# A gather kernel's first aggregation: two fetched units in every group, and the row numbers made by VectorE

## The chip, the cores and the metric

The kernel runs on one core of a Trainium2 chip. The metric is the device time of one execution in microseconds, as the median of several runs. The engines are called as in the profile: PE (TensorE, matrix products), DVE (VectorE), ACT (ScalarE), POOL (GpSimd) and SP (SyncE, which only issues transfers here).

## The reference

Two graph layers with a normalisation before each. There are N = 12,500 nodes with 64 features and E = 200,000 edges (`src` to `dst`), sorted by `dst`. The change touches the first of the two sums over edges in the first layer.

```python
def _sage_conv(x, src, dst, Wl, Wr, b):
    agg = jax.ops.segment_sum(x[src], dst, num_segments=N)
    cnt = jax.ops.segment_sum(jnp.ones((src.shape[0],), x.dtype), dst, num_segments=N)
    mean = agg / jnp.maximum(cnt, 1.0)[:, None]
    return mean @ Wl.T + b + x @ Wr.T
...
h = jnp.maximum(_layernorm(x, axis=-1), 0.0)
# first layer: two aggregations
h1 = jax.nn.relu(_sage_conv(h, src, dst, W1l, W1r, b1))
x = x + _sage_conv(h1, src, dst, W2l, W2r, b2)
# second layer: a message per edge from both ends and the edge's own features, averaged over src
...
```

## The kernel before, in words

The node table is split into three bf16 parts per feature, and lies both in SBUF (`k.parts`) and in HBM (`k.parts_table`). The 200,000 edges go through in 53 blocks of 3,840 (`NB`, `BE`). Within a block the edges are put into slots by the window of 256 nodes that holds their source: 49 windows with 128 slots each. A window's 128 slots are called a unit here, and seven units (`GU`) are a group, so a block has seven groups (`NG`).

An aggregation (`conv`) brings each unit's source rows to the slots and sums them by destination. There are two ways to bring the rows:

- Expanding, on PE: DVE compares the slots' source numbers with the node numbers (`hot_t`, line 1127), PE multiplies this one-hot matrix by the window's rows (line 975), two products a unit, and ACT copies the result out of PSUM (line 1061).
- Fetching, on POOL: an indirect DMA reads the 128 rows of a unit from HBM into `got` (line 949). It needs the row numbers of the slots in `index`.

In both ways PE then multiplies the rows by a second one-hot matrix (`hot_d`, a comparison on DVE in `same_number`, line 148) and sums them in PSUM (line 992). `fetched` says how many units of each group are fetched, always the last ones: before the change 1, 2, 1, 2, 1, 2, 1, which is ten units a block. The other units of a group are expanded in three steps (`steps`) of at most two units.

The function runs twice. The first time (`sorting` true) it also sorts the following blocks' edges into slots, so that DVE, PE and ACT carry the operations of `Sorting` between the groups: `member`, `planes`, `ranks`, `rank`, `rank_quads` and `slot_hot` on DVE. In that run POOL makes the row numbers itself, once a block, in `number_rows`: the slots' sources plus the first row of each unit's window (line 935), then a cast to unsigned integers (line 937). In the second run the sources are all known, DVE adds them once for all blocks, and ACT casts them block by block; there the node numbers that `hot_d` is compared with come from PSUM (`nodes_ps`).

The order of work is written out by hand: each engine has a list of operations for a block, split into `first` and `second`, and semaphores hold the engines to each other. `got` has one buffer a group. A gather of a block therefore waits until PE has summed the same group of the block before (`reduced`), and PE waits for `got_landed` ahead of a group's fetched units.

Of the kernel before, what the change touches and what calls it, by code (L numbers as in the profile page):

```python
# [5 lines left out]
P = 128  # L6
# [6 lines left out]
NB = -(-E // BE)  # L13
# [12 lines left out]
GU = 7  # L26
NG = SRC_WINDOWS // GU
# [4 lines left out]
FETCHED = 2  # L32
# [19 lines left out]
ALU = mybir.AluOpType  # L52
# [42 lines left out]
def pair(make, s, *a):  # L95
    return several(2, make, s, *a)


def wait_alone(eng, sem, value):


    if not isinstance(value, int):
        value = eng.to_reg(value)
    eng.wait_ge(sem, 1)
    eng.wait_ge(sem, value)
# [8 lines left out]
MANY = 1 << 20  # L114
# [19 lines left out]
def wide(v, n, shape):  # L134

    return v.unsqueeze(n).to_broadcast(shape)
# [7 lines left out]
def same_number(dve, hot, nodes, number, g):  # L144


    shape = [P, GU, SW // QUAD, QUAD]
    return dve.tensor_tensor(hot[:].rearrange("p u (n q) -> p u n q", q=QUAD), wide(quads(nodes), 1, shape),  # L148
                             wide(number[:, GU * g:GU * (g + 1), :], 2, shape), ALU.is_equal)
# [679 lines left out]
def conv(nc, k, name, sorting):  # L829

    with ExitStack() as own:
        o = Own(nc, own, name)
        cols = D1 if sorting else D
        fetched = [1 + g % 2 for g in range(NG)]
        steps = [[(u, min(u + 2, GU - n)) for u in range(0, GU - n, 2)] for n in fetched]
        ns = len(steps[0])
        bs, cut, banks, bufs, most = NG * ns, 8, 2 if sorting else 3, 3, (GU - min(fetched)) * P
# [1 line left out]
        s = Sorting(k, o) if sorting else None  # L839
# [10 lines left out]
        wide_cols = PARTS * D + (1 if sorting else 0)  # L850
        rows_ps, sums = several(banks, o.psum, "rows_ps", [P, 512]), pair(o.psum, "sums", [P, 512])
        got, index = [o.tmp(f"got{g}", [P, n, PARTS * D + 2], BF16) for g, n in enumerate(fetched)], pair(o.tmp, "index", [P, NG, FETCHED], U32)
        got_landed, done = k.got_landed, 0 if sorting else NB
        index_made, rows_numbered = o.sems("index_made", "rows_numbered")
        if sorting:
            row_no = o.tmp("row_no", [P, NG, FETCHED])
        else:
            row_of = o.tmp("row_of", [P, NB, NG, FETCHED])
            nodes_kept = o.sem("nodes_kept")
            nodes_ps = o.psum("nodes_ps", [P, 512])  # L860
        moved_ps = s.slot_ps[:, 256:512] if sorting else o.psum("moved_ps", [P, 512])[:, 256:512]
        landed = several(NG, o.sem, "landed")
        begun, hot_t_made, hot_d_made, expanded, copied, reduced, summed, dst_ready, moved, added = o.sems(
            "begun", "hot_t_made", "hot_d_made", "expanded", "copied", "reduced", "summed", "dst_ready", "moved", "added")
# [26 lines left out]
        def sorts(b, lag):  # L891

            return sorting and (not isinstance(b, int) or 0 <= b + lag < NB)
# [26 lines left out]
        @block.gpsimd  # L920
        def _(pool):
            pool.memset(k.acc[:], 0.0).then_inc(begun, 1)
            if sorting:
                pool.tensor_copy(s.tile_rows[:], wide(k.ident_b[0:BT, 0:BT], 2, [BT, BT, P])).then_inc(s.tables_made, 1)
            else:
                pool.memset(zero[:], 0.0).then_inc(zero_made, 1)

            def number_rows(b, h, n):

                if n >= 2:  # L930

                    wait_alone(pool, reduced, NG * (b - 1))
                wait_alone(pool, s.slots_taken, b + 1)
                units = k.slot_src[:, bass.ds(b, 1), :].rearrange("p b (g u) -> p (b g) u", u=GU)[:, :, GU - FETCHED:GU]
                pool.tensor_tensor(row_no[:], units, k.first_row[:], ALU.add).then_inc(rows_numbered, 1)
                wait_alone(pool, rows_numbered, b + 1)
                pool.tensor_copy(index[h][:], row_no[:]).then_inc(index_made, 1)

            def fetch(b, h, n):
                if sorting:  # L940
                    number_rows(b, h, n)
                wait_alone(pool, index_made, b + 1)
                for g in range(NG):
                    if n >= 1:

                        wait_alone(pool, reduced, NG * (b - 1) + g + 1)
                    for f in range(fetched[g]):
                        at = FETCHED - fetched[g] + f
                        pool.indirect_dma_start(got[g][:, f, 0:PARTS * D], None, k.parts_table, bass.IndirectOffsetOnAxis(ap=index[h][:, g, at:at + 1], axis=0)).then_inc(got_landed[g], 16)  # L949

            if sorting:

                pool.wait_ge(begun, 2)
            for b in range(2):
                fetch(b, b, b)
            with pool.Fori(1, NB // 2) as i:
                for h in range(2):
                    fetch(2 * i + h, h, MANY)
            fetch(NB - 1, (NB - 1) % 2, MANY)
            if not sorting:  # L960
                pool.tensor_tensor(k.x[:], k.x[:], wide(k.conv_b[1][:], 1, [P, WINDOWS, D]), ALU.add)

        @block.tensor
        def _(pe):
# [14 lines left out]
            def reduce(b, h, n, i):  # L979
                g, (u0, u1) = i // ns, steps[i // ns][i % ns]  # L980
                if i % ns == 0:
                    pe.wait_ge(hot_d_made, NG * b + g + 1)
                if i == 0 and n >= 2:

                    pe.wait_ge(summed, b - 1)
                here = [(u, rows[i % bufs][:, u - u0, 0:wide_cols]) for u in range(u0, u1)]
                if i % ns == ns - 1 and fetched[g]:
                    pe.wait_ge(got_landed[g], 16 * fetched[g] * (done + b + 1))
                    here += [(GU - fetched[g] + f, got[g][:, f, 0:wide_cols]) for f in range(fetched[g])]
                for u, row in here:  # L990
                    for v in range(2):
                        mm = pe.matmul(sums[h][:, v * wide_cols:(v + 1) * wide_cols], hot_d[home[g]][:, u, v * P:(v + 1) * P], row,  # L992
                                       start=(i == 0 and u == 0 and v == 0), stop=(i == bs - 1 and u == GU - 1), skip_group_check=True)
                if i % ns == ns - 1:
                    mm.then_inc(reduced, 1)
# [118 lines left out]
        def _(dve):  # L1114
# [4 lines left out]
            def make_hot(b, h, n, g):  # L1119
# [13 lines left out]
                    dve.wait_ge(reduced, number + 1 - since[g])  # L1133
                same_number(dve, hot_d[hot], k.nodes_b[:] if sorting else nodes_ps[:, 0:SW // 2].bitcast(BF16), dst_of[h], g).then_inc(hot_d_made, 1)

            def take(b, h, n):

                dve.wait_ge(reduced, NG * b + NG)
                dve.tensor_scalar(moved_to[:], k.iota[:], k.shift_to[:, bass.ds(b, 1)], None, ALU.is_equal)
                both = sums[h][:, 0:2 * wide_cols].rearrange("p (v d) -> p v d", v=2)  # L1140
                if sorting:
                    dve.tensor_copy(block_sum[:, :, D:D1], both[:, :, PARTS * D:])
                dve.tensor_reduce(block_sum[:, :, 0:D], both[:, :, 0:PARTS * D].rearrange("p v (i d) -> p v d i", i=PARTS), AX, ALU.add).then_inc(summed, 1)

            def add(b, n):
                at = dve.value_load(k.block_row[0:1, bass.ds(b, 1)], min_val=0, max_val=WINDOWS - 1)
                dve.wait_ge(moved, b + 1)
                if n >= 1:

                    dve.wait_ge(added, b)  # L1150
                part = k.acc[:, bass.ds(at, 3), 0:cols]
                dve.tensor_tensor(part, part, moved_ps[:, 0:3 * cols].rearrange("p (v d) -> p v d", v=3), ALU.add).then_inc(added, 1)
# [14 lines left out]
            def second(b, h, n):  # L1167
                m = n if n == MANY else n + 2
                for g in range(3, NG):
                    if n >= 0:  # L1170
                        make_hot(b, h, n, g)
                    if g in (3, 4) and sorts(b, 2):
                        s.plane(dve, b + 2, h, m, g - 3)
                    if g == 4 and n >= 1:
                        add(b - 1, n if n == MANY else n - 1)
                    if g == 5 and sorts(b, 2):
                        s.choose(dve, b + 2, m)
                    if g == 6 and sorts(b, 2):
                        s.sum_chosen(dve, b + 2, m)
                    if g == 5 and sorting and isinstance(b, int) and b == NB - 2:  # L1180
                        s.put_places(dve)
                if not isinstance(b, int) or b + 1 in range(NB):
                    make_hot(b + 1, 1 - h, n if n == MANY else n + 1, 0)
                if sorts(b, 2):
                    s.spread_rank(dve, b + 2)
                    for j in range(PIECES - 1):
                        s.slots(dve, b + 2, m, j)

            dve.wait_ge(begun, 2)
            if not sorting:  # L1190
                link(dve, dve.tensor_copy(nodes_ps[:, 0:SW // 2], k.nodes_b[:].bitcast(F32)), nodes_kept, 1)
                units = k.slot_src[:].rearrange("p b (g u) -> p b g u", u=GU)[:, :, :, GU - FETCHED:GU]
# [649 lines left out]
```

## Time and profile before

| | |
|---|---|
| time, median of 3 runs | 4525.87 us (4482.08 to 4534.72) |
| profiled execution | 4435.44 us |
| its span, first to last instruction | 4433.7 us |
| mean granted clock of TensorE | 0.932 |
| busy: PE, DVE, POOL, ACT | 3730.8, 3798.9, 3054.4, 1928.4 us |

The span holds a setup, the first aggregation (its gathers start at 144 us and its `hot_d` comparisons end at 1284 us), the second aggregation (until about 2180 us) and the sums over the second layer's edges. Engines are busy together, so the shares do not add up. A row of the timeline gives the start in us, the duration in us, engine, line, operation, what is written and read, the count of instructions taken together, and in square brackets the idle time of the engine before it with what ended it. A POOL row for a gather is the time in which POOL makes the transfer's descriptors; the transfer itself runs on.

### The profile page before, as it was taken

How to read it: one execution, taken by the hardware profiler on the slowest of the kernel's cores; microseconds unless marked ns; L12 is line 12 of the kernel's file. 1: busy time of each engine (PE TensorE's matmuls, PEld its weight loads, DVE VectorE, ACT ScalarE, POOL GpSimd, SP SyncE). 2: the span in 40 equal slices, each digit the busy share in tenths (PEclk: the TensorE clock that was granted, in tenths of full speed). 3: DMA queues.
4: the chain of work that ended last, by engine and by line, in shares of the span. 5: the costliest groups of instructions: out<-in, count | busy, mean ns of one | idle time of the engine just before them, and what ended most of it. 6: DMA issues, size and time to landing. Idle time of an engine off the chain costs nothing. (4 is left out here: it accounts for less than half of the span.)

```text
span 4433.7 us, 173716 instructions
## 1 busy us (share of the span) xinstructions
PE 3730.8 (84%) x65081; PEld 3585.6 (81%) x65081; DVE 3798.9 (86%) x6745; ACT 1928.4 (43%) x4426; POOL 3054.4 (69%) x2761
## 2 busy tenths in 40 slices
PE   4799999999978999999567888888888788887776
PEld 3688888888878999999567778888888788887776
DVE  7799999999987888888858888889888888888887
ACT  3455555555545666666343232223222232332322
POOL 1688888888735666666527777777777777777770
PEclk9899999999998999999778988899998999998999
DMA  5233333333325545455235555555555555555542
GB/s 104 68 83 81 84 85 83 83 83 82 84 68 162 118 118 119 117 119 118 47 97 175 175 163 162 162 164 173 175 175 158 160 165 168 175 175 173 161 148 61
DMA packets 480865, 561.81 MB, mean 127 GB/s; under 512 B 180370, under 2 KB 437249, under 8 KB 480246
## 3 DMA queue, kind: packets, MB, share of 16 engines
q1 hardware_dynamic: 394998, 451.65, 35.9%
q0 software_dynamic: 84032, 103.47, 10.0%
q8 instruction: 365, 5.98, 0.5%
q10 hardware_dynamic: 1426, 0.35, 0.0%
q14 instruction: 44, 0.36, 0.0%
HBM read 478.31 MB, written 76.83 MB: 125 GB/s over the span
## 5 line engine op out<-in xcount | busy, mean ns | idle before, releaser
L1332 POOL DMA_INDIRECT sorted_edges<-edge_rows,edge_index x1566 | 1552.4, 991 | 561.5 <-issue 462.8
L949 POOL DMA_INDIRECT conv_got<-parts_table,conv_index x1060 | 1323.6, 1249 | 470.2 <-issue 234.6
L1061 ACT CAST conv_rows<-conv_rows_ps 128x384 bf16<-128x384 f32 x2226 | 1020.4, 458 | 685.2 <-PE conv_rows_ps L975 666.7
L975 PE MATMUL conv_rows_ps<-parts,conv_hot_t 128*128 128x192 bf16 x8268 | 1052.5, 247 | 82.1 <-DVE conv_hot_t L1127 82.1
L992 PE MATMUL conv_sums<-conv_rows,conv_hot_d 128*128 128x193 bf16 (+1 forms) x8268 | 1055.5, 247 | 1.3 <-DMA conv_got<-parts_table,conv_index 1.3
L1393 PE MATMUL edge_sums<-edge_parts,edge_hot 128*128 128x64 bf16 (+1 forms) x15582 | 603.5, 201 | 332.1 <-DVE acc L1553 332.1
L1393 PEld LDWEIGHTS edge_sums<-edge_parts,edge_hot 128*128 128x128 bf16 x15582 | 562.5, 103 | 346.7 <-DVE acc L1553 291.7
L975 PEld LDWEIGHTS conv_rows_ps<-parts,conv_hot_t 128*128 128x128 bf16 x8268 | 698.1, 98 | 105.0 <-issue 55.0
L992 PEld LDWEIGHTS conv_sums<-conv_rows,conv_hot_d 128*128 128x128 bf16 x8268 | 722.2, 98 | 2.9 <-DMA conv_got<-parts_table,conv_index 2.1
L1378 PE MATMUL edge_a_ps<-parts,edge_hot_t 128*128 128x64 bf16 x15582 | 573.8, 200 | 30.9 <-issue 20.4
L1127 DVE TENSOR_SCALAR conv_hot_t<-conv_slot_row,node_of 128x768 bf16<-128x768 bf16 (+1 forms) x1484 | 553.9, 414 | 30.0 <-PE conv_rows_ps L975 26.4
L1378 PEld LDWEIGHTS edge_a_ps<-parts,edge_hot_t 128*128 128x128 bf16 x15582 | 536.1, 103 | 34.4 <-issue 23.7
L148 DVE TENSOR_TENSOR conv_hot_d<-conv_nodes_ps,conv_dst_of 128x1792 bf16<-128x1792 bf16 x371 | 402.6, 1085 | 91.1 <-PE conv_sums L992 90.8
L148 DVE TENSOR_TENSOR conv_hot_d<-nodes_b,conv_dst_of 128x1792 bf16<-128x1792 bf16 x371 | 400.8, 1080 | 57.4 <-PE conv_sums L992 57.4
L1553 DVE TENSOR_TENSOR acc<-acc,edge_sums 128x455 f32<-128x455 f32 x742 | 428.1, 617 | 1.4 <-PE edge_sums L1393 1.4
L1442 ACT CAST edge_parts<-edge_a_ps 128x448 bf16<-128x448 f32 x371 | 199.9, 539 | 521.9 <-DVE edge_a_ps L1533 501.0
L1361 PE MATMUL edge_rows_ps<-edge_attr_w,edge_attr_t 128*128 128x64 f32 x3132 | 399.7, 280 | 2.0 <-issue 2.0
L148 DVE TENSOR_TENSOR edge_hot<-edge_nodes_ps,edge_src_of 128x1792 bf16<-128x1792 bf16 x371 | 399.4, 1077 | 0.0
L1361 PEld LDWEIGHTS edge_rows_ps<-edge_attr_w,edge_attr_t 128*128 128x128 f32 x3132 | 393.0, 201 | 5.7 <-issue 5.4
L1438 ACT ACTIVATE edge_parts<-edge_a_ps 128x448 bf16<-128x448 f32 x371 | 205.3, 553 | 402.1 <-DVE edge_a_ps L1529 390.2
L1533 DVE SCALAR_TENSOR_TENSOR edge_a_ps<-edge_a_ps,edge_parts 128x448 f32<-128x448 f32 x371 | 230.9, 622 | 143.1 <-ACT edge_parts L1438 142.8
L1431 ACT COPY edge_rows<-edge_rows_ps 128x384 f32<-128x384 f32 x261 | 125.4, 480 | 505.9 <-DMA sorted_edges<-edge_rows,edge_index 473.9
(183 smaller groups left out, 4496.0 us busy)
## 6 DMA issues: line engine op xcount, KB each, us to landing
edge_slot_row<-slot_rows SPq DMA_DIRECT2D x371, 224.0 KB
edge_edges<-sorted_edges SPq DMA_DIRECT2D x371, 224.0 KB
conv_slot_row<-slot_rows SPq DMA_DIRECT2D x424, 192.0 KB, 3.1
conv_slot_row<-slot_rows SPq DMA_DIRECT2D x318, 160.0 KB
edge_dst_row<-dst_rows SPq DMA_DIRECT2D x261, 192.0 KB
edge_attr<-in_edge_attr SPq DMA_DIRECT2D x260, 192.0 KB
sorted_edges<-edge_rows,edge_index POOLq DMA_INDIRECT x1566
conv_got<-parts_table,conv_index POOLq DMA_INDIRECT x1060
```

The lines of the kernel that those rows point to most:

```text
L148: return dve.tensor_tensor(hot[:].rearrange("p u (n q) -> p u n q", q=QUAD), wide(quads(nodes), 1, shape), wide(number[:, GU * g:GU * (g + ...
L949: pool.indirect_dma_start(got[g][:, f, 0:PARTS * D], None, k.parts_table, bass.IndirectOffsetOnAxis(ap=index[h][:, g, at:at + 1], axis=0)) ...
L975: mm = pe.matmul(rows_ps[(bs * h + i) % banks][:, at:at + PARTS * D], hot_t[home[g]][:, v, u * P:(u + 1) * P], k.parts[:, 2 * (GU * g + u) ...
L992: mm = pe.matmul(sums[h][:, v * wide_cols:(v + 1) * wide_cols], hot_d[home[g]][:, u, v * P:(v + 1) * P], row, start=(i == 0 and u == 0 and ...
L1061: act.copy(rows[i % bufs][:, 0:n, 0:PARTS * D], rows_ps[(bs * h + i) % banks][:, 0:n * PARTS * D].rearrange("p (u d) -> p u d", u=n)).then ...
L1127: last = dve.tensor_scalar(hot_t[hot][:, v, 0:n_cols], slot_row[lane[g]][:, 0:n_cols], k.node_of[:, v:v + 1], None, ALU.is_equal)
L1332: pool.indirect_dma_start(k.sorted, bass.IndirectOffsetOnAxis(ap=index[h][0:used, at:at + 1], axis=0), rows[j][0:used, t, :], None).then_i ...
L1361: pe.matmul(rows_ps[to][:, t, :], attr_t[to][:, t // 2, :], k.edge_attr_w[:, t % 2, :], start=(t == 0), stop=False, skip_group_check=True)
L1378: mm = pe.matmul(a_ps[at][:, u, :], hot_t[at][:, v, u * P:(u + 1) * P], k.parts[:, 2 * (GU * j + u) + v, i, :], start=(v == 0 and i == 0), ...
L1393: mm = pe.matmul(to[:, 0:n], hot[at][:, u, v * P:(v + 1) * P], parts[at][:, u, i, 0:n], start=(i == 0), stop=(i == PARTS - 1), skip_group_ ...
L1533: dve.scalar_tensor_tensor(a_ps[at][:, 0:GU, :], a_ps[at][:, 0:GU, :], 0.0, parts[at][:, :, 0, 0:D], ALU.max, ALU.subtract).then_inc(left_ ...
L1553: dve.tensor_tensor(part, part, sums[half][:, 0:GU * D1].rearrange("p (w d) -> p w d", d=D1), ALU.add).then_inc(added, 1)
```

## The change

In the first aggregation every group fetches two units, 14 a block for ten, and expands five for five or six. The row numbers are made by DVE in one operation that adds and writes unsigned integers, behind the comparisons of group 3 (groups count from 0) of the block before, and POOL's two operations are gone. The number at which PE takes a gather of the second aggregation as landed is changed to match. The second aggregation keeps its ten units.

```diff
     with ExitStack() as own:
         o = Own(nc, own, name)
         cols = D1 if sorting else D
-        fetched = [1 + g % 2 for g in range(NG)]
+        fetched = [2] * NG if sorting else [1 + g % 2 for g in range(NG)]
         steps = [[(u, min(u + 2, GU - n)) for u in range(0, GU - n, 2)] for n in fetched]
...
-        got_landed, done = k.got_landed, 0 if sorting else NB
+        got_landed, done = k.got_landed, 0 if sorting else 16 * FETCHED * NB
         index_made, rows_numbered = o.sems("index_made", "rows_numbered")
-        if sorting:
-            row_no = o.tmp("row_no", [P, NG, FETCHED])
-        else:
+        if not sorting:
...
-            def number_rows(b, h, n):
-
-                if n >= 2:
-
-                    wait_alone(pool, reduced, NG * (b - 1))
-                wait_alone(pool, s.slots_taken, b + 1)
-                units = k.slot_src[:, bass.ds(b, 1), :].rearrange("p b (g u) -> p (b g) u", u=GU)[:, :, GU - FETCHED:GU]
-                pool.tensor_tensor(row_no[:], units, k.first_row[:], ALU.add).then_inc(rows_numbered, 1)
-                wait_alone(pool, rows_numbered, b + 1)
-                pool.tensor_copy(index[h][:], row_no[:]).then_inc(index_made, 1)
-
             def fetch(b, h, n):
-                if sorting:
-                    number_rows(b, h, n)
                 wait_alone(pool, index_made, b + 1)
...
-                    pe.wait_ge(got_landed[g], 16 * fetched[g] * (done + b + 1))
+                    pe.wait_ge(got_landed[g], done + 16 * fetched[g] * (b + 1))
...
+            def number_rows(b, h, n):
+
+                if n >= 2:
+
+                    dve.wait_ge(reduced, NG * (b - 1))
+                dve.wait_ge(s.slots_taken, b + 1)
+                units = k.slot_src[:, bass.ds(b, 1), :].rearrange("p b (g u) -> p (b g) u", u=GU)[:, :, GU - FETCHED:GU]
+                dve.tensor_tensor(index[h][:], units, k.first_row[:], ALU.add).then_inc(index_made, 1)
+
...
                     if g in (3, 4) and sorts(b, 2):
                         s.plane(dve, b + 2, h, m, g - 3)
+                    if g == 3 and sorts(b, 1):
+                        number_rows(b + 1, 1 - h, n if n == MANY else n + 1)
```

POOL's order in the loop over blocks, before the change, from the end of one block's gathers to the next block's third group (`conv_got` are the fetched rows, `REGISTER_ALU` rows belong to semaphore waits):

```order
L935 ISA [waits conv1_slots_taken]
L935 TENSOR_TENSOR conv_row_no<-slot_src,first_row 128x14
L937 CAST conv_index<-conv_row_no 128x14 [waits conv1_rows_numbered]
L103 REGISTER_ALU [waits conv1_index_made]
L949 DMA conv_got<-parts_table,conv_index 128x192 [waits conv1_reduced]
L103 REGISTER_ALU
L949 DMA conv_got<-parts_table,conv_index 128x192 [waits conv1_reduced]
L949 DMA conv_got<-parts_table,conv_index 128x192
L103 REGISTER_ALU
L949 DMA conv_got<-parts_table,conv_index 128x192 [waits conv1_reduced]
```

The same place with the change:

```order
L103 ISA [waits conv1_index_made]
L934 DMA conv_got<-parts_table,conv_index 128x192 [waits conv1_reduced]
L934 DMA conv_got<-parts_table,conv_index 128x192
L103 REGISTER_ALU
L934 DMA conv_got<-parts_table,conv_index 128x192 [waits conv1_reduced]
L934 DMA conv_got<-parts_table,conv_index 128x192
L103 REGISTER_ALU
L934 DMA conv_got<-parts_table,conv_index 128x192 [waits conv1_reduced]
L934 DMA conv_got<-parts_table,conv_index 128x192
```

The two numbering rows are gone, and each group has two gathers behind one wait.

DVE's order at groups 3 and 4 before the change (`conv_hot_t` and `conv_hot_d` are the two one-hot matrices, `conv_planes` belongs to the sorting of a later block):

```order
L1127 TENSOR_SCALAR conv_hot_t<-conv_slot_row,node_of 128x640
L148 TENSOR_TENSOR conv_hot_d<-nodes_b,conv_dst_of 128x1792 [waits conv1_reduced]
L666 TENSOR_TENSOR conv_planes<-conv_member,conv_number 128x30x52 [waits conv1_member_made,conv1_scattered]
L1125 ISA [waits conv1_landed4]
L1127 TENSOR_SCALAR conv_hot_t<-conv_slot_row,node_of 128x768 [waits conv1_expanded]
```

And with the change:

```order
L1112 TENSOR_SCALAR conv_hot_t<-conv_slot_row,node_of 128x640
L148 TENSOR_TENSOR conv_hot_d<-nodes_b,conv_dst_of 128x1792 [waits conv1_reduced]
L666 TENSOR_TENSOR conv_planes<-conv_member,conv_number 128x30x52 [waits conv1_member_made,conv1_scattered]
L1128 ISA [waits conv1_slots_taken,conv1_reduced]
L1128 TENSOR_TENSOR conv_index<-slot_src,first_row 128x14
L1110 ISA [waits conv1_landed4]
L1112 TENSOR_SCALAR conv_hot_t<-conv_slot_row,node_of 128x640 [waits conv1_expanded]
```

The two rows of line 1128 are new; the `hot_t` of group 4 behind them compares 640 columns for 768.

## Rows read from the trace of the kernel before

**Rows 1.** Busy time by engine, 700 to 1000 us: us and instructions, then clock, DMA share.

```profile
700.00:1000.00 300.00, 281.47 (x3836) 255.15 (x3834) 283.57 (x476) 171.14 (x449) 246.73 (x169) 1.00 0.34 83
```

**Rows 2.** Waits, 700 to 1000 us: who for whom, us in total, times, longest.

```profile
DVE conv_hot_d L148 <- PE conv_sums L992: 15.0, 14, 1.1
PE conv_rows_ps L975 <- DVE conv_hot_t L1127: 12.9, 14, 0.9
```

**Rows 3.** POOL's instructions by line, 700 to 1000 us: busy us, mean ns, idle before.

```profile
L949 POOL DMA_INDIRECT conv_got<-parts_table,conv_index x141 | 216.4, 1535 | 52.1 <-issue 29.9 <-POOL conv_index L937 13.7 <-PE conv_sums L992 8.5
```

**Rows 4.** The same view of the second aggregation, 1500 to 1800 us.

```profile
L949 POOL DMA_INDIRECT conv_got<-parts_table,conv_index x201 | 196.5, 978 | 104.7 <-ACT conv_index L1076 46.3 <-issue 46.2 <-PE conv_sums L992 12.2
```

**Rows 5.** Timeline of POOL, one block of the first aggregation: start, duration, operation.

```profile
720.57 2.42 POOL L949 DMA_INDIRECT conv_got<-parts_table,conv_index  x1 [0.91 <-POOL conv_index L937]
723.30 1.64 POOL L949 DMA_INDIRECT conv_got<-parts_table,conv_index  x1 [0.30 <-issue]
725.24 0.95 POOL L949 DMA_INDIRECT conv_got<-parts_table,conv_index  x1 [0.30 <-issue]
726.50 0.94 POOL L949 DMA_INDIRECT conv_got<-parts_table,conv_index  x1 [0.31 <-issue]
727.74 0.95 POOL L949 DMA_INDIRECT conv_got<-parts_table,conv_index  x1 [0.30 <-issue]
729.00 0.94 POOL L949 DMA_INDIRECT conv_got<-parts_table,conv_index  x1 [0.30 <-PE conv_sums L992]
730.24 1.69 POOL L949 DMA_INDIRECT conv_got<-parts_table,conv_index  x1 [0.30 <-issue]
732.24 1.49 POOL L949 DMA_INDIRECT conv_got<-parts_table,conv_index  x1 [0.30 <-PE conv_sums L992]
734.03 2.91 POOL L949 DMA_INDIRECT conv_got<-parts_table,conv_index  x1 [0.30 <-issue]
737.24 1.36 POOL L949 DMA_INDIRECT conv_got<-parts_table,conv_index  x1 [0.30 <-issue]
738.62 0.32 POOL L935 TENSOR_TENSOR conv_row_no<-slot_src,first_row 128x14 f32<-128x14 f32 x1
739.07 2.04 POOL L937 CAST conv_index<-conv_row_no 128x14 uint32<-128x14 f32 x1
742.02 2.42 POOL L949 DMA_INDIRECT conv_got<-parts_table,conv_index  x1 [0.91 <-POOL conv_index L937]
```

**Rows 6.** Timeline of DVE in the same block.

```profile
723.05 1.07 DVE L148 TENSOR_TENSOR conv_hot_d<-nodes_b,conv_dst_of 128x1792 bf16<-128x1792 bf16 x1
724.04 0.93 DVE L718 TENSOR_TENSOR conv_ranks<-conv_ranks,conv_member 128x1470 bf16<-128x1470 bf16 x1
724.89 0.74 DVE L1127 TENSOR_SCALAR conv_hot_t<-conv_slot_row,node_of 128x768 bf16<-128x768 bf16 x2
726.71 1.09 DVE L148 TENSOR_TENSOR conv_hot_d<-nodes_b,conv_dst_of 128x1792 bf16<-128x1792 bf16 x1 [1.08 <-PE conv_sums L992]
...
733.42 1.08 DVE L148 TENSOR_TENSOR conv_hot_d<-nodes_b,conv_dst_of 128x1792 bf16<-128x1792 bf16 x1
734.42 0.82 DVE L746 TENSOR_TENSOR conv_slot_hot<-iota_b,conv_rank_quads 128x1280 bf16<-128x1280 bf16 x1
735.16 0.96 DVE L654 TENSOR_TENSOR conv_member<-iota_b,conv_number 128x1560 bf16<-128x1560 bf16 x1
...
738.50 0.67 DVE L1127 TENSOR_SCALAR conv_hot_t<-conv_slot_row,node_of 128x640 bf16<-128x640 bf16 x2
...
740.09 0.96 DVE L666 TENSOR_TENSOR conv_planes<-conv_member,conv_number 128x1560 bf16<-128x1560 bf16 x1
```

**Rows 7.** Timeline of PE in the same block.

```profile
735.20 0.33 PE L992 MATMUL conv_sums<-conv_got,conv_hot_d 128*128 128x193 bf16 x2
735.37 0.60 PE L759 MATMUL conv_slot_ps<-conv_planes,conv_slot_hot 128*128 128x98 bf16 x10
```

**Rows 8.** DVE's smallest conversion by line, 700 to 1000 us: busy us, mean ns, idle before.

```profile
L736 DVE CAST conv_rank_quads<-conv_rank 128x120 bf16<-128x120 f32 x14 | 2.9, 208 | 0.0
```

## The prediction

> **What bounds the kernel now.** I read the busy times by stretch first, because only the first aggregation changes: one steady block repeats there, and 300 us of it hold 14 blocks. Its length is read from the start of the same gather in two successive blocks, 742.02 - 720.57 = 21.45 us [rows 5]. In that stretch PE is busy 281 us of 300 and DVE 284 us, at a granted clock of 1.00, the 2.4 GHz level [rows 1]: two engines that are nearly full. The list of waits says how they bound each other: DVE waits 15.0 us in 14 blocks for PE's sums, PE 12.9 us for DVE's `hot_t` [rows 2]. So a block is one loop through both, and POOL, at 247 us [rows 1], looks like the engine with room.
>
> The timeline of POOL says otherwise. Follow it through a block [rows 5]: ten gathers, the two numbering operations, and the next block's first gather, each starting 0.02 to 0.31 us after the end of the one before it, and 0.91 us only after the cast. Two of the pauses are put down to PE's sums, but at 0.30 us they are no longer than the others: POOL never waits for another engine here. POOL has no time left, and the missing share of its busy time is the 0.30 us that each gather costs between instructions. It keeps pace because its durations stretch: a gather takes 0.94 us when nothing disturbs it and up to 2.91 us otherwise, with a mean of 1535 ns [rows 3], while in the second aggregation the same gathers from the same line take 978 ns [rows 4].
>
> What stretches them is seen by laying DVE's timeline beside POOL's. The gather at 734.03 begins inside a `hot_d` comparison, with a `slot_hot` and a `member` behind it without a gap; the last ends at 736.12, and the gather 0.82 us later [rows 5, 6]. The gather at 723.30 begins inside the `hot_d` that ends at 724.12 and itself ends 0.82 us after that. The gather at 726.50 begins 0.21 us before a `hot_d` and takes 0.94 us. All these DVE operations are TENSOR_TENSOR with both sources in SBUF, and the second aggregation, where the comparison takes its node numbers from `conv_nodes_ps`, lacks the effect [rows 4]. So a gather that starts inside such an operation stands until it, and any that follow it directly, have ended, and then needs its last 0.83 us. The cast before the gathers, 2.03 and 2.04 us for 14 numbers a partition, is held in the same way [rows 5].
>
> **The change, part by part.**
>
> *POOL, removed.* The numbering and its cast leave: 0.32 + 2.04 us, and 0.6 us of the 0.91 us ahead of the first gather. From the end of the last gather to the start of the first one it is 742.02 - 738.60 = 3.42 us, of which 0.30 us stays: 3.1 us a block.
>
> *POOL, added.* Four gathers a block, 14 for 10. Undisturbed, one costs 0.95 + 0.30 = 1.25 us, so 14 cost 17.5 us, the floor of POOL's block. To that comes the time held. DVE goes through its list once a block, whatever POOL does, so I price holds by the block and not by the gather. Beyond 0.945 us each, the ten gathers of the block shown hold 1.48 + 0.70 + 0.75 + 0.55 + 1.96 + 0.42 = 5.9 us [rows 5]; with the cast, held for 2.04 - 0.32 = 1.7 us, it is 7.6 us. The new gathers fill the place of the cast and meet what it met. So POOL's block comes to between 17.5 + 5.9 = 23.4 us and 17.5 + 7.6 = 25.1 us; I take the middle, 24.2 us.
>
> *PE.* Four groups expand one unit less: 8 matmuls a block. Two take 0.17 us [rows 7], so 0.7 us a block lies on the loop of PE and DVE. That loop would come to some 20.8 us at best. As POOL's 24.2 us is longer, this is worth nothing.
>
> *DVE.* Four groups compare 640 columns for 768: a pair takes 0.67 us for 0.74 us [rows 6], so 0.3 us less. The numbering comes in, 128x14: the small cast of 128x120 takes 208 ns [rows 8] and POOL's own 0.32 us [rows 5], so 0.1 to 0.3 us more. The two cancel. It also adds a wait, behind which all of DVE stands, for the block's slots. POOL passed that wait at 738.62 without delay [rows 5]; DVE gets there behind group 3's `planes`, which ends at 741.05 [rows 6], so I cost the wait at nothing. If it did bite, `hot_t` of group 4 and then PE would be late. The index of the next block is thus ready well before POOL has done the present one.
>
> *ACT and the loads of SP.* Four copies and four loads a block become shorter; neither engine bounds (ACT is busy 171 us of 300 [rows 1]), and the DMA engines, at a share of 0.34, take four more gathers. Nothing.
>
> *The sum.* From 21.45 to 24.2 us is 2.75 us a block, 53 blocks: +146 us. POOL's lead is used up first: it fetches the next block's group 0 at 720.57, PE uses that group's rows at 735.20 [rows 5, 7], and of the 12 us between gather and use about 10 can be lost before PE waits. So +136 us. The profiled execution, 4435 us, becomes 4571 us. Its time is 2.0% under the median of the three runs, 4525.87 us; the difference carried to the median gives **4662 us**, 3.0% slower. POOL becomes what PE waits for, PE what DVE waits for.
>
> **A rule weighed.** The gather at 725.24 starts inside a `hot_t`, a TENSOR_SCALAR with one bf16 source in SBUF, and takes 0.95 us [rows 5, 6]: that operation does not hold it. The Trainium skill's page SBUF — State Buffer (Who interferes with whom) states that copies, casts and `tensor_scalar` in a two-port mode lock GpSimd out for the whole instruction. By it the change would cost far more: rival 5.
>
> **The rivals.**
>
> 1. *POOL is held, as above* (0.62). With 23.4 to 25.1 us, less the lead, it is +93 to +183 us: 4619 to 4709 us.
>
> 2. *POOL is held longer* (0.13). For it: the `hot_d` at 723.05 is followed by `ranks`, also with two sources in SBUF, and yet the gather of 723.30 got in between them [rows 5, 6]; in a shifted pattern that and the new numbering may hold too, 1 to 2 us more. At 26.5 us a block it is 5.05 x 53 - 10 = +258 us: 4784 us. Against it: a stalled DVE leaves pauses in which gathers pass.
>
> 3. *POOL is held less* (0.15). The pattern of starts repeats in each block, so a new one may fall between DVE's comparisons: with 4.4 us held, POOL's block is 21.9 us, +14 us after the lead: 4540 us.
>
> 4. *POOL keeps pace, and PE's saving shows* (0.06). It decides at 20.8 - 17.5 = 3.3 us held a block, for 5.9 us now. Then 0.65 x 53 = -34 us: 4492 us, not slower. For it is only that POOL's pattern could lock to the gaps; against it, that ten gathers found no better one.
>
> 5. *`hot_t` holds the gathers as well* (0.02). Seven pairs of 0.67 to 0.74 us a block are up to 5 us more, 29 us a block, about +400 us: 4920 us. The gather at 725.24 speaks against it, and so do the 978 ns of [rows 4], where the same comparisons run. This is what that page of the Trainium skill would make of the change.
>
> 6. *The change doesn't do what it says* (0.02): the numbering waits on DVE, the index comes late and POOL idles as well. At 1 us a block, +189 us.
>
> **The numbers.** About 2% (90 us) is what a measurement of this kernel can tell from no change, as the three runs lie 1.2% apart. The likeliest is case 1, 4662 us. The range runs from 4570 us (the upper part of case 3) to 4750 us (the lower part of case 2), and leaves out about 2 in 10. Slower by over 2%: nearly all of case 1 and cases 2, 5 and 6, 0.78. Within 2%: case 3, half of case 4 and the edge of case 1, 0.20. Faster: 0.02.
>
> **What would show it.** In the changed profile, in the first aggregation: 14 gathers a block on POOL with nothing but 0.30 us between them; a block of 23.4 to 25.1 us; PE's sums waiting for the landing of `conv_got`, which they hardly do now; DVE's waits for PE grown by some 3 us a block; no stretch by the new numbering, at 0.1 to 0.3 us; the second aggregation and the edge sums unchanged. I am wrong if POOL shows waits for PE's sums (then it keeps pace), if its gathers average under 1.2 us, or if the block grows while POOL has gaps other than 0.30 us.

## The result, and the profile after

The changed kernel takes 4649.15 us (median of 10 runs) where the kernel before, in ten runs by now, takes 4467.48 us. The ratio is 1.0429, with a 95% interval of 1.0387 to 1.0472: slower. Ratios compare fast runs alone: a run more than 1.5% above the fastest of its kernel is left out of them. The profiled execution took 4686.35 us, with a span of 4684.3 us.

In the table a block's length is the spacing of DVE's additions to `acc`, one a block, averaged over blocks 10 to 45 of the first aggregation. "Held" is worked out: the number of gathers a block, times their mean duration less the undisturbed 0.945 us.

| kernel | gathers a block | block, us | mean gather, ns | held, us a block |
|---|---|---|---|---|
| before | 10 | 21.45 | 1535 | 5.9 (and 1.7 on the cast) |
| changed | 14 | 25.47 | 1522 | 8.1 |

From the first of these additions to the last, the first aggregation went from 1102.9 to 1306.5 us, +203.6 us. The second kept its 789 us. The remaining 47 us between the two profiled spans are not the change's: the setup, the step between the aggregations and the step ahead of the edge sums each come in two lengths (the first gather starts at 144 or at 172 us; from the first aggregation's last addition to the second's first it is 102 to 108 or about 121 us; from the last of these to the first gather of the edge sums 107 or 132 us), and so does the edge sum (2003 or 2030 us). Kernels below that share the code of those steps show both lengths; the kernel of experiment 1, profiled twice, starts its gathers at 144 us in one profile and at 172 us in the other.

Busy time in the same stretch as [rows 1], in the changed kernel:

```profile
700.00:1000.00 300.00, 244.22 (x3125) 210.30 (x3123) 237.82 (x410) 137.21 (x375) 249.69 (x166) 0.97 0.32 73
```

PE fell from 281 to 244 us and DVE from 284 to 238 us; POOL, at 250 us, is now the busiest. The waits in that stretch, which answer to [rows 2] (PEld is the load of PE's weights):

```profile
PEld conv_sums L977 <- DMA conv_got<-parts_table,conv_index: 63.0, 52, 2.6
PE conv_sums L977 <- DMA conv_got<-parts_table,conv_index: 51.2, 50, 2.4
DVE conv_hot_d L148 <- PE conv_sums L977: 35.5, 18, 3.0
DVE conv_hot_t L1112 <- PE conv_rows_ps L960: 17.6, 12, 2.2
```

PE, which hardly waited for a landing before, waits 51 us for gathers; DVE waits for PE 53 us in 11.8 blocks, 4.5 us a block for 1.1. POOL's instructions by line, as in [rows 3]:

```profile
L934 POOL DMA_INDIRECT conv_got<-parts_table,conv_index x166 | 252.6, 1522 | 50.6 <-issue 44.5 <-PE conv_sums L977 6.1
```

166 gathers at 1.522 us and 50.6 us between them fill the 300 us. The timeline of POOL shows gathers that are held and one that isn't:

```profile
907.83 0.95 POOL L934 DMA_INDIRECT conv_got<-parts_table,conv_index  x1 [0.30 <-issue]
...
921.68 1.29 POOL L934 DMA_INDIRECT conv_got<-parts_table,conv_index  x1 [0.30 <-issue]
923.27 2.98 POOL L934 DMA_INDIRECT conv_got<-parts_table,conv_index  x1 [0.30 <-issue]
926.56 2.24 POOL L934 DMA_INDIRECT conv_got<-parts_table,conv_index  x1 [0.30 <-issue]
```

And DVE's timeline over the same places:

```profile
905.61 1.09 DVE L148 TENSOR_TENSOR conv_hot_d<-nodes_b,conv_dst_of 128x1792 bf16<-128x1792 bf16 x1 [3.01 <-PE conv_sums L977]
907.80 1.00 DVE L718 TENSOR_TENSOR conv_ranks<-conv_ranks,conv_member 128x1470 bf16<-128x1470 bf16 x1 [1.09 <-ACT conv_ranks L713]
...
922.86 0.67 DVE L1112 TENSOR_SCALAR conv_hot_t<-conv_slot_row,node_of 128x640 bf16<-128x640 bf16 x2
923.45 1.08 DVE L148 TENSOR_TENSOR conv_hot_d<-nodes_b,conv_dst_of 128x1792 bf16<-128x1792 bf16 x1
924.45 0.96 DVE L666 TENSOR_TENSOR conv_planes<-conv_member,conv_number 128x1560 bf16<-128x1560 bf16 x1
925.34 0.17 DVE L1128 TENSOR_TENSOR conv_index<-slot_src,first_row 128x14 uint32<-128x14 f32 x1
925.43 0.67 DVE L1112 TENSOR_SCALAR conv_hot_t<-conv_slot_row,node_of 128x640 bf16<-128x640 bf16 x2
```

The gather of 923.27 begins inside a `hot_t`, stands through it and through the `hot_d` and `planes` that follow, and ends at 926.25, 0.84 us after `planes`; the new numbering behind them takes 0.17 us and does not lengthen that. The numbering has no idle time ahead of it: its wait for the slots costs nothing.

This is the place where POOL's cast stood in the kernel before, ahead of group 3's `hot_d` and `planes` [rows 5, 6], and what is held here is most of what is new in the gathers. Between 300 and 1400 us, in 43 blocks, 51 gathers begin 0.03 to 0.24 us ahead of a `hot_d`. For 43 of them, one a block and each 0.18 or 0.19 us ahead, a `hot_t` ran right up to the `hot_d`: they take 2.98 us, so 2.04 us held. The other 8 began while DVE stood idle, and take 0.95 us. All other gathers together were held 6.0 us a block, about as much as the ten of the kernel before.

### The profile page after: what moved, and what is told of

Same layout as the page of the kernel before. It is cut to its first block and busy times, and to the rows that moved or that the text cites. A ratio compares the mean times of both kernels' runs of the same rounds, so it can differ in the third digit from the quotient of the medians.

```text
span 4684.3 us, 172797 instructions
## 1 busy us (share of the span) xinstructions
PE 3833.6 (82%) x64657; PEld 3622.3 (77%) x64657; DVE 3796.3 (81%) x6798; ACT 1897.7 (41%) x4426; POOL 3227.4 (69%) x2867
## 5 line engine op out<-in xcount | busy, mean ns | idle before, releaser
L934 POOL DMA_INDIRECT conv_got<-parts_table,conv_index x1272 | 1637.3, 1287 | 515.8 <-issue 319.6
L1328 POOL DMA_INDIRECT sorted_edges<-edge_rows,edge_index x1566 | 1525.1, 974 | 587.7 <-issue 466.0
L1046 ACT CAST conv_rows<-conv_rows_ps 128x384 bf16<-128x384 f32 (+1 forms) x2226 | 984.0, 442 | 904.2 <-PE conv_rows_ps L960 888.9
L977 PE MATMUL conv_sums<-conv_rows,conv_hot_d 128*128 128x192 bf16 (+1 forms) x7844 | 1040.3, 251 | 220.4 <-DMA conv_got<-parts_table,conv_index 220.0
L960 PE MATMUL conv_rows_ps<-parts,conv_hot_t 128*128 128x192 bf16 x7844 | 1034.1, 250 | 45.3 <-DVE conv_hot_t L1112 44.9
L977 PEld LDWEIGHTS conv_sums<-conv_rows,conv_hot_d 128*128 128x128 bf16 x7844 | 683.6, 100 | 273.5 <-DMA conv_got<-parts_table,conv_index 269.3
L960 PEld LDWEIGHTS conv_rows_ps<-parts,conv_hot_t 128*128 128x128 bf16 x7844 | 675.8, 99 | 65.6 <-DVE conv_hot_t L1112 38.2
L1112 DVE TENSOR_SCALAR conv_hot_t<-conv_slot_row,node_of 128x640 bf16<-128x640 bf16 (+1 forms) x1484 | 538.4, 403 | 109.5 <-PE conv_rows_ps L960 103.0
L1374 PE MATMUL edge_a_ps<-parts,edge_hot_t 128*128 128x64 bf16 x15582 | 559.2, 198 | 12.8 <-DVE edge_hot_t L1518 10.5
L977 PE MATMUL conv_sums<-conv_got,conv_hot_d 128*128 128x193 bf16 (+1 forms) x2544 | 340.9, 251 | 0.0
```

The costliest lines, as they stand in the source:

```text
L960: mm = pe.matmul(rows_ps[(bs * h + i) % banks][:, at:at + PARTS * D], hot_t[home[g]][:, v, u * P:(u + 1) * P], k.parts[:, 2 * (GU * g + u) ...
L1046: act.copy(rows[i % bufs][:, 0:n, 0:PARTS * D], rows_ps[(bs * h + i) % banks][:, 0:n * PARTS * D].rearrange("p (u d) -> p u d", u=n)).then ...
L1112: last = dve.tensor_scalar(hot_t[hot][:, v, 0:n_cols], slot_row[lane[g]][:, 0:n_cols], k.node_of[:, v:v + 1], None, ALU.is_equal)
L1328: pool.indirect_dma_start(k.sorted, bass.IndirectOffsetOnAxis(ap=index[h][0:used, at:at + 1], axis=0), rows[j][0:used, t, :], None).then_i ...
L1374: mm = pe.matmul(a_ps[at][:, u, :], hot_t[at][:, v, u * P:(u + 1) * P], k.parts[:, 2 * (GU * j + u) + v, i, :], start=(v == 0 and i == 0), ...
```

## Experiments

The theory: POOL sets the changed kernel's block, and it is slow because gathers stand while DVE runs certain operations with both sources in SBUF (held). Rivals: the transfers or their landing (the moment their data has arrived) set the block; DVE's numbering, or its wait in DVE's queue, costs the time.

**1. Take away what holds.** The node numbers that `hot_d` is compared with are laid in PSUM in the first aggregation too. A bank is freed for that by putting the sorting's count beside the turned rows.

```diff
-        self.count_ps, self.rank_ps, self.slot_ps = o.psum("count_ps", [P, 512]), ...
+        self.rank_ps, self.slot_ps = ...
+        self.count_ps = self.row_ps[:, 512:1024].bitcast(F32)
...
-same_number(dve, hot_d[hot], k.nodes_b[:] if sorting else nodes_ps[:, 0:SW // 2].bitcast(BF16), dst_of[h], g)
+same_number(dve, hot_d[hot], nodes_ps[:, 0:SW // 2].bitcast(BF16), dst_of[h], g)
```

> The changed kernel, with the node numbers that the hot_d comparison reads laid in PSUM in the first aggregation too (the count of the sorting moves into the bank of the turned rows to free one). 14 gathers, nothing else different. Held theory (gathers stand while DVE runs an operation with two sources in SBUF): hot_d no longer holds; what still holds is planes twice, slot_hot three times and member, some 2 to 4 us a block, so POOL needs 19.5 to 21.5 us, and the block falls from 25.47 us to the loop of PE and DVE, 20.8 to 21.5 us; gathers average 1.05 to 1.25 us for 1522 ns; about -215 us, 4430 us. Rival, the transfers themselves or their landing bound the block: still 25 us and more. Rival, DVE's numbering and its wait are the cost: still 25 us and more.

POOL's instructions by line and the waits, 700 to 1000 us:

```profile
L935 POOL DMA_INDIRECT conv_got<-parts_table,conv_index x201 | 229.0, 1139 | 72.8 <-issue 44.2 <-DVE conv_index L1129 15.7 <-PE conv_sums L978 12.9
```

```profile
PE conv_rows_ps L961 <- DVE conv_hot_t L1113: 13.5, 14, 1.0
DVE conv_hot_d L148 <- PE conv_sums L978: 11.7, 14, 0.8
```

The block is 20.96 us, gathers average 1139 ns, POOL waits for the index, and PE and DVE wait for each other again as in [rows 2]. The time is 4432.07 us, ratio to before 0.9921 (0.9874 to 0.9967). This takes 4.5 us a block off the changed kernel, and they come from one operand's place: the moved count changes nothing that shows, as the same edit in the kernel before (experiment 7) leaves its block at 21.38 us for 21.45. Neither the transfers nor the numbering were touched, so both rivals are out.

What is still held is 2.6 us a block. A gather takes 0.945 us undisturbed and ends some 0.83 us after an operation that held it, so what counts is the operation that runs about 0.12 us after its start (an estimate from these two). By that, `slot_hot` holds 1.9 us, `ranks` and `hot_t` 0.3 us each and `planes` 0.2 us. `hot_t` has one source in SBUF, and it holds briefly:

```profile
705.56 1.12 POOL L935 DMA_INDIRECT conv_got<-parts_table,conv_index  x1 [0.31 <-issue]
```

```profile
705.50 0.67 DVE L1113 TENSOR_SCALAR conv_hot_t<-conv_slot_row,node_of 128x640 bf16<-128x640 bf16 x2
```

The row is a pair; the gather stands until the first of the two has ended, at 705.87. The gathers that begin inside a `hot_d`, which now reads one source from PSUM, take 0.94 to 0.96 us.

**2. The numbering alone.** DVE numbers, ten units are fetched as before.

```diff
-        fetched = [2] * NG if sorting else [1 + g % 2 for g in range(NG)]
+        fetched = [1 + g % 2 for g in range(NG)]
```

> One part of the change alone: DVE numbers the rows in one operation, and ten units are fetched as before. Held theory: POOL has 12.5 us of gathers and pauses and 5 to 7 us held, 17.5 to 19.5 us, and waits for PE's sums; the block stays 21.3 to 21.6 us and the time within 0.5% of the kernel before. Rival, DVE's numbering and the wait in its queue are the cost: most of the 4 us a block stay, 24 us and more, +150 us.

```profile
L934 POOL DMA_INDIRECT conv_got<-parts_table,conv_index x140 | 214.6, 1533 | 86.9 <-DVE conv_index L1128 48.5 <-issue 34.1 <-PE conv_sums L977 4.3
```

Block 21.53 us, ratio 1.0019 (0.9971 to 1.0067). The numbering costs nothing that the time shows, and brings nothing: POOL only waits 3.5 us a block for the index. It does not wait mainly for PE's sums, as I had expected; the index of the next block comes later than POOL could use it. So POOL stands idle behind group 3's `planes`, where the cast was and where the changed kernel has a gather, and its ten gathers are held 10 x (1.533 - 0.945) = 5.9 us a block.

**3. A third of the bytes.** The gathers fetch 64 of 192 columns; two of the three parts are left out of the sums.

```diff
-pool.indirect_dma_start(got[g][:, f, 0:PARTS * D], None, k.parts_table, ...
+pool.indirect_dma_start(got[g][:, f, 0:D] if sorting else got[g][:, f, 0:PARTS * D], None, k.parts_table, ...
```

> The changed kernel, each of the 14 gathers of the first aggregation fetching 64 of the 192 columns (the other two of the three parts are left out), so a third of the bytes and the same descriptors. Held theory: POOL's work is the same, block 25.2 to 25.7 us, gathers at 1.5 us. Rival, transfers bound the block: 21 to 23 us.

```profile
L934 POOL DMA_INDIRECT conv_got<-parts_table,conv_index x166 | 251.2, 1513 | 50.6 <-issue 44.8 <-PE conv_sums L977 5.8
```

Block 25.57 us, 166 gathers in 300 us as in the changed kernel. The size of the transfers does not set the block here.

**4. Fewer gathers, same plan.** Ten of the 14 are issued; PE sums what lies in the buffers of the other four units.

```diff
-                    for f in range(fetched[g]):
+                    for f in range((1, 2, 1, 2, 1, 2, 1)[g] if sorting else fetched[g]):
```

> The changed kernel's plan (five expanded units a group, numbering on DVE, PE summing 14 fetched units), but only ten gathers are issued; the second unit of groups 0, 2, 4 and 6 is left out and PE sums what lies there. Held theory: POOL keeps pace, and the saving of PE shows: block 20.7 to 21.1 us. Rival, DVE's numbering is the cost: 24 us and more. Rival, the shorter expanded list upsets the loop of PE and DVE: 21.5 us and more.

```profile
L934 POOL DMA_INDIRECT conv_got<-parts_table,conv_index x143 | 256.5, 1794 | 43.6 <-issue 30.5 <-PE conv_sums L977 13.1
```

Block 20.96 us: the saving on the loop of PE and DVE is 0.49 us a block, where I had put it at 0.65, and it shows only when POOL keeps up. But POOL does not get idle. Ten gathers stretch to 1794 ns and fill the block: 8.5 us held.

**5. Twelve of 14.** Is held time fixed, or does it shrink when POOL is pressed?

> The changed kernel's plan with twelve gathers a block issued (the second unit of groups 2 and 5 is left out). A fixed hold of about 8 us a block, as the changed kernel shows: 12 x 1.245 + 8.0 = 22.9 us a block. Holds that adapt (ten gathers filled a block of 20.96 us with 8.5 us held, without delaying it): POOL locks to the loop of PE and DVE and the block stays 20.96 us, gathers then averaging 20.96 / 12 - 0.30 = 1.45 us.

```profile
L934 POOL DMA_INDIRECT conv_got<-parts_table,conv_index x157 | 256.7, 1635 | 47.8 <-issue 39.9 <-PE conv_sums L977 7.9
```

Block 23.28 us, 12 x (1.635 - 0.945) = 8.3 us held. So with ten, twelve and 14 gathers of this plan 8.5, 8.3 and 8.1 us are held a block: nearly a constant, as DVE goes through its list once a block. In each of the three kernels one gather a block stands 2.04 us behind a `hot_t` at the cast's old place. Of the two expectations the fixed hold, 22.9 us, comes near, and the one that adapts, 20.96 us, fails. Two gathers more cost 2.2 us. The near-constant is not general: in experiment 2, with ten gathers and the same numbering, POOL has nothing to run at that place and 5.9 us are held.

**6. 14 units, numbering on POOL.** `number_rows` goes back to POOL, the rest of the change stays.

> The other part of the change alone: 14 units fetched, POOL numbers the rows in two operations as before. Held theory: POOL has 3.1 us more a block than in the changed kernel, less what the cast takes over of the hold: 26.5 to 28.6 us a block, +53 to +165 us against the changed kernel. If POOL did not set the block: 25.5 us.

```profile
L949 POOL DMA_INDIRECT conv_got<-parts_table,conv_index x169 | 228.8, 1354 | 59.6 <-issue 42.1 <-POOL conv_index L937 8.4 <-PE conv_sums L992 8.3
L937 POOL CAST conv_index<-conv_row_no 128x14 uint32<-128x14 f32 x13 | 7.3, 565 | 1.7
```

A miss: 25.05 us in the one run, 0.4 us less than with the numbering on DVE, although POOL has two operations more. The cast, 2036 ns in the kernel before, takes 565 ns here, and gathers average 1354 ns, 5.7 us held. POOL's steps now meet DVE's operations at other points, and its blocks vary between 22.8 and 28.2 us, as the changed kernel's do between 22.1 and 27.8 us (blocks 10 to 45). So the near-constant 8 us holds for the arrangement of experiments 4 and 5; where POOL's steps fall matters by 2 us and more, and nothing in the rows of before tells it.

**7. Does holding cost the kernel before anything?** PSUM operand, nothing else.

> The kernel before with the node numbers of hot_d in PSUM and nothing else. Held theory: POOL gets free, but the loop of PE and DVE sets the block, which stays 21.4 to 21.6 us; gathers 1.0 to 1.25 us for 1535 ns, and POOL waits. If holds cost the kernel before anything: under 21.2 us.

```profile
L950 POOL DMA_INDIRECT conv_got<-parts_table,conv_index x140 | 137.6, 983 | 89.0 <-PE conv_sums L993 60.1 <-issue 29.0
L938 POOL CAST conv_index<-conv_row_no 128x14 uint32<-128x14 f32 x14 | 4.4, 313 | 1.8
```

Gathers fall from 1535 to 983 ns, the cast to 313 ns, POOL waits for PE, and the block is 21.38 us for 21.45. Before the change POOL was full only because held time had filled it; PE and DVE set the block.

**8. The counter-test.** In the kernel before, the second aggregation's `hot_d` takes its numbers from SBUF.

> The kernel before with the node numbers of hot_d in SBUF in the second aggregation too, so the counter-test there. Held theory: the second aggregation's gathers, 978 ns, become 1.2 to 1.6 us, and its block, 15.0 us, stays or grows to at most 17 us, as ten gathers and pauses take 12.5 us undisturbed; the first aggregation unchanged. If the source of hot_d is not what holds the gathers: 978 ns and 15.0 us.

The second aggregation, 1500 to 1800 us:

```profile
L949 POOL DMA_INDIRECT conv_got<-parts_table,conv_index x181 | 247.8, 1369 | 55.2 <-issue 31.1 <-PE conv_sums L992 19.2 <-ACT conv_index L1076 4.9
```

Gathers go from 978 ns [rows 4] to 1369 ns, and its 53 blocks from 790 to 872 us, first addition to last. The place of one operand makes and removes the effect.

**9. The reduction of the ranks, earlier.** With experiment 1 the loop of PE and DVE sets the block again, with 0.8 us in which DVE waits at the last group's `hot_d`. The reduction of the ranks is moved there.

```diff
                 last.then_inc(hot_t_made, 1)
+                if g == NG - 1 and between is not None:
+                    between()                      # s.sum_chosen(dve, b + 2, m)
                 if g == 0:
                     dve.wait_ge(dst_ready, b + 1)
...
-                    if g == 6 and sorts(b, 2):
+                    if g == 6 and sorts(b, 2) and n < 0:
                         s.sum_chosen(dve, b + 2, m)
```

> The changed kernel with node numbers in PSUM (as in e1_psum) and, on DVE, the reduction of the ranks (1.68 us) moved from behind the last group's hot_d to ahead of it, where DVE waits 0.8 us a block for PE's sums. If the block of 20.96 us is set by the loop of PE and DVE: 0.5 to 0.9 us a block less, 20.1 to 20.5 us, so 26 to 48 us under e1_psum. If POOL sets it (14 x 1.245 = 17.4 us and what planes, slot_hot and member hold, 2.7 to 3.5 us): 20.2 to 20.96 us, and POOL's waits for PE and for the index go to nothing.

> The same kernel as e1_psum, on the same chip as e8_rank_early, for the comparison: block 20.96 us again, time 0.98 to 1.00 of the kernel before.

Busy time, 700 to 1000 us, and POOL by line, of the kernel with the earlier reduction:

```profile
700.00:1000.00 300.00, 293.68 (x4012) 264.11 (x4011) 298.44 (x529) 172.37 (x483) 235.36 (x212) 1.00 0.42 93
```

```profile
L935 POOL DMA_INDIRECT conv_got<-parts_table,conv_index x212 | 235.4, 1110 | 64.7 <-issue 58.6 <-DVE conv_index L1131 4.3 <-PE conv_sums L978 1.8
```

The block is 19.91 us, 1.05 us less than in experiment 1 and below the 20.1 to 20.5 us that I expected if PE and DVE set it. DVE is busy 298 us of 300, and POOL too has nothing but some 0.30 us between its gathers, as in the kernel before, so which of the two keeps the block from being shorter was not tried. The time is 4402.34 us where the kernel before had 4464.07 us on the same chip, 0.986 by the medians; the ratio is 0.978 (0.972 to 0.984), but only two of this kernel's six runs count in it, so how much faster the kernel is stays unclear. The profiles give 1.54 us a block, 1.8% of the time. Experiment 1 alone, run again, had the block of 20.96 us and a ratio of 1.0004 (0.9966 to 1.0042): its 0.6% by the block cannot be told from no change between these two measurements.

## Why the prediction was right, and where it was off

- **The direction and the mechanism held.** POOL became the bound, with 0.30 us between gathers; PE waits for landings, DVE for PE, +3.4 us a block where some 3 were forecast. Experiments 1 and 8 show that DVE's operand causes it, 3 that transfers don't, 2 that numbering doesn't.
- **The term that was mis-sized is the time held.** I took 6.7 us a block, the middle between 5.9 (gathers alone) and 7.6 (with the cast). It measured 8.1 us, so the block was 17.4 + 8.1 = 25.5 us for 24.2, outside the 23.4 to 25.1 that I gave. That the new gathers meet at the cast's place what the cast met was true in full and not by half: one gather a block stood there for 2.04 us, against some 1.7 us for the cast, and the others for 6.0 us. Experiments 4 and 5 show 8.3 to 8.5 us with ten and twelve gathers too; where POOL has nothing to run at that place, 5.9 us remain (experiment 2).
- **The sum was therefore short.** +136 us was forecast, 3.0%; the first aggregation grew by 203.6 us, and the ratio is 4.3%. By the ratio the forecast took in about 70% of the loss. That the time forecast, 4662 us, lies 13 us from 4649 us is luck: the median of before came down from 4525.87 to 4467.48 us with more runs, and from there the same sum gives 4603 us.
- **POOL's lead** of about 10 us was worth some 5 us: 52 x 4.02 - 203.6. This is an estimate, as the blocks at both ends of the aggregation are shorter than the average.
- **PE's saving** was 0.49 us a block for 0.65 (experiment 4), and worth nothing in the changed kernel, as said. **DVE's numbering** took 0.17 us, within 0.1 to 0.3.
- **The removal of POOL's numbering**, 3.1 us a block off POOL in my sum, is the weakest step: experiment 6 puts it back and gains 0.4 us. Half of the 3.4 us it took was held time, which went away only where nothing else stood in its place.
- **The rival that `hot_t` holds gathers too** is out at its price and right in kind, and here a reading of the prediction failed: that this operation does not hold a gather. The gather of 725.24, on which that rested, began 0.02 us after the second `hot_t` of its pair, which starts at 725.22 (the row of 724.89 in [rows 6] is both), and was let through. The one of 705.56 in experiment 1 came later in its `hot_t` and stood until it ended. Alone this is 0.3 us a block there, far from the rival's 5 us. In the changed kernel a `hot_t` keeps the gather of 923.27 until the `hot_d` behind it takes over, so it belongs to the 2.04 us that the sum had by half.
- The Trainium skill's page SBUF — State Buffer (Who interferes with whom) states that operations such as `tensor_scalar` in a two-port mode contend with GpSimd, where whoever issues first blocks the other, and that a DVE operation with two SBUF inputs contends with a GpSimd instruction that reads SBUF. For the first these traces agree by the 1.12 us of the gather of 705.56, if `hot_t` runs in such a mode, which no run here shows; for the second they agree by experiments 1 and 8.

## What to carry to other kernels

An engine whose timeline has no gaps is full, even when its busy share says 82% and nobody waits for it yet; ask what its durations are made of before giving it more work. Held time belongs to the engine that holds: price it once for each pass of that engine's list, and when the held instruction is taken away, ask whether another will stand in its place. In the changed kernel a gather did, for 2.04 us; in experiment 2 POOL was idle there and nothing of its work was held. An operation that holds a gather for less than 0.2 us alone, as `hot_t` does in experiment 1, can keep it until the next long one begins. Where POOL makes descriptors beside DVE, moving one operand of DVE's widest two-source operation into PSUM was worth 4.5 us of a 25.5 us block.

## What the runs showed that was not expected

- Which of two comes first decides. Between 300 and 1400 us of the changed kernel, 30 gathers begin 0.07 to 0.75 us into `ranks` and all are held (1.01 to 1.69 us), as in the other operations with two sources in SBUF. Five begin 0.02 or 0.03 us into it, the one of 907.83 among them: they take 0.95 us, and `ranks` takes 0.99 to 1.00 us where it mostly takes 0.94 us. So the hold goes both ways.
- A long DVE operation need not hold: in the kernel before, between 300 and 1200 us, 83 gathers begin inside the reduction of the ranks, 1.68 us with one source in SBUF, and all take 0.94 or 0.95 us.
- Held time filled POOL up to exactly the block of PE and DVE, 21.45 us in the kernel before and 20.96 us in experiment 4, with the same durations in every block. When POOL set the block itself, blocks varied: least with twelve gathers (22.0 to 23.9 us), most with 14 (22.1 to 27.8 us, and 22.8 to 28.2 us in experiment 6). Why the even pattern arises was not settled.
- The steps between the stages come in two lengths that differ by up to 28 us, from one profile to another, in kernels with the same code there. It is part of the noise against which 0.6% could not be told.
